# Graph attention: the bounds of the spans made on GpSimd, and a new order of VectorE's work in odd heads

**Profiler page.** The page is one execution under the profiler, slowest core; times in us unless marked ns, Lnnn a source line. Parts: engine busy times, 40 slices in busy tenths (PEclk is TensorE's granted clock), DMA queues, the critical chain, the costliest instruction groups (busy, mean ns, idle before and its releaser), DMA issues. The chain is left out here.

```text
span 2220.7 us, 43460 instructions
## 1 busy us (share of the span) xinstructions
PE 1847.6 (83%) x16094; PEld 1415.3 (64%) x16095; DVE 1751.0 (79%) x1831; ACT 1195.8 (54%) x2209; POOL 115.0 (5%) x225
## 2 busy tenths in 40 slices
PE   3666666799778888888888888894899999899997
PEld 2666665344467666676667666674688888755655
DVE  5999998000589999999999999976688888677276
ACT  1566665000586767767777677765666666500201
POOL 4000000100000000000000000000000000011010
PEclk9999999899999999999999999986899999999999
DMA  4789998999043144413442144324355555299193
GB/s 113 217 250 250 251 250 243 252 272 272 17 120 73 51 120 120 120 27 95 120 120 63 58 120 120 91 62 89 89 119 118 118 118 148 91 383 394 64 409 149
DMA packets 482577, 341.91 MB, mean 154 GB/s; under 512 B 322696, under 2 KB 474528, under 8 KB 475856
## 3 DMA queue, kind: packets, MB, share of 16 engines
q1 hardware_dynamic: 476864, 337.05, 54.7%
q10 hardware_dynamic: 4928, 2.20, 0.4%
q0 software_dynamic: 720, 1.77, 0.3%
HBM read 214.05 MB, written 126.94 MB: 154 GB/s over the span
## 5 line engine op out<-in xcount | busy, mean ns | idle before, releaser
L1082 ACT ACTIVATE exponentials<-gr_ps,att_cols 128x256 f32<-128x256 f32 (+1 forms) x1300 | 488.6, 486 | 184.2 <-PE gr_ps L937 181.9
L937 PE MATMUL gr_ps<-ident,gr_r 128*128 128x128 f32 (+1 forms) x2500 | 377.6, 291 | 70.7 <-DVE gr_r L1289 68.8
L937 PEld LDWEIGHTS gr_ps<-ident,gr_r 128*128 128x128 f32 (+1 forms) x2500 | 283.0, 148 | 152.2 <-issue 128.8
L970 PE MATMUL gr_ps<-exponentials,heads 128*33 128x128 f32 (+1 forms) x5000 | 357.6, 276 | 14.1 <-DVE exponentials L1295 14.1
L1295 DVE SCALAR_TENSOR_TENSOR exponentials<-exponentials,gr_count_t 128x3072 f32<-128x3072 f32 (+1 forms) x104 | 341.2, 3281 | 24.8 <-ACT exponentials L1082 24.2
L1256 DVE CUSTOM_DVE_ANT_0 gr_unread<-gr_src_rows,gr_closed 128x3125 bf16<-128x3125 f32 (+1 forms) x100 | 344.3, 3443 | 14.3 <-ACT gr_src_rows L1136 13.9
L571 PE MATMUL bm_ps<-bm_hot 128*100 128x100 bf16 (+1 forms) x3168 | 221.6, 225 | 106.9 <-DVE bm_hot L522 106.9
L970 PEld LDWEIGHTS gr_ps<-exponentials,heads 128*33 128x33 f32 x5000 | 250.4, 112 | 78.2 <-issue 51.4
L571 PEld LDWEIGHTS bm_ps<-bm_hot 128*100 128x100 bf16 x3168 | 205.1, 125 | 123.5 <-DVE bm_hot L522 123.5
L605 ACT ACTIVATE bm_stage<-bm_ps 96x800 f32<-96x800 f32 x264 | 206.3, 829 | 122.6 <-PE bm_ps L571 119.6
L522 DVE TENSOR_TENSOR bm_hot<-bm_hot,near 128x2400 bf16<-128x2400 bf16 x132 | 185.8, 1408 | 18.9
(11 more groups left out here) (308 smaller groups left out, 1996.2 us busy)
## 6 DMA issues: line engine op xcount, KB each, us to landing
adjacency<-bm_stage SPq DMA_DIRECT2D x264, 300.0 KB, 3.3
count_pair<-adjacency SPq DMA_DIRECT2D x37, 1600.0 KB, 8.6
count_more<-count_by_source SPq DMA_DIRECT2D x30, 1600.0 KB, 8.5
count_by_source<-gr_count_t SPq DMA_DIRECT2D x12, 3200.0 KB, 17.2
gr_src_rows<-adjacency SPq DMA_DIRECT2D x20, 1600.0 KB, 15.1
count_pair<-count_by_source SPq DMA_DIRECT2D x20, 1600.0 KB, 8.7
count_more<-adjacency SPq DMA_DIRECT2D x13, 1600.0 KB, 8.4
gr_count_t<-adjacency SPq DMA_DIRECT2D x5, 1600.0 KB, 14.9
```

The lines of the kernel that those rows point to most:

```text
L937: last = pe.transpose(ps[:, i % RINGS, c:c + n], r[0:n, slot(g, h) + j, s * P:(s + 1) * P], k.ident[0:n, 0:n])
L970: last = pe.matmul(ps[j * PAIR:j * PAIR + C + 1, 7, 0:rows(g)], heads[:, h, s, :], e[:, s, c:c + rows(g)], start=s == 0, stop=s == NT - 1, ...
L1082: last = act.activation(e[:, s, places(g, h)], ps[:, i % RINGS, c:c + w], ACT.Exp, bias=cols[:, h, s:s + 1])
```

**Starting point.**

| what | value |
|---|---|
| time, median of three runs (lowest to highest) | 2221.52 us (2220.92 to 2224.22) |
| the profiled execution's own time, and its span | 2222.41 us, 2220.7 us |
| busy over the whole span: PE, DVE, ACT, POOL | 83%, 79%, 54%, 5% |
| `best`, L1256: one of 100, mean | 3443 ns |
| `span`, L1289: one of 100, mean | 1921 ns |
| the four small operations of `level`, L1271 to L1277, mean of one | 162 to 164 ns |
| idle before the exponentials' `weigh_first` on DVE, between 600 and 1500 us, summed over 48 | 5.2 us, ended by ACT |
| GpSimd's addition of the diagonal, L870, 128x128, of 14 listed from 560 us on up to 935.61 us, shortest and longest | 0.45 us, 2.00 us |
| GpSimd's memset of 128x150, L875 | 0.22 us |
| from one super tile's first L870 to the next's (929.68 to 1001.18 us) | 71.50 us |

**Task.**

```python
h = (x @ W).reshape(n, HEADS, C)
a_s = jnp.einsum('nhc,hc->nh', h, att_src)
a_d = jnp.einsum('nhc,hc->nh', h, att_dst)
e = jax.nn.leaky_relu(a_s[src] + a_d[dst], NEG_SLOPE)      # slope 0.2
m = jax.ops.segment_max(e, dst, num_segments=n)
p = jnp.exp(e - m[dst])
z = jax.ops.segment_sum(p, dst, num_segments=n)
alpha = p / (z[dst] + EPS_SOFTMAX)
out = jax.ops.segment_sum(h[src] * alpha[:, :, None], dst, num_segments=n)
```

**Patch.**

`level` moves from VectorE's list to GpSimd's and is written anew: five operations on tiles of 128x2x2 (the last writes 128x2x2x2), chained by four semaphore steps, in place of four. The products that it adds (minus the destination's term, and the two shifts) come ready from the projection, for which the mixed columns grow from 12 to 16 of 4 heads' terms (WIDTH 140 to 144). GpSimd does `level` for heads 2 and 3 ahead of the diagonal's additions for the next super tile, and `level` for the next heads 0 and 1 behind them. VectorE's order changes in odd heads alone: both `best` operations come first and `weigh_first` behind them, where `weigh_first` stood between the two.

```diff
+            def level(g, pair):                      # in GpSimd's block
+                w = width(g)
+                hs = slice(TWO * pair, TWO * pair + TWO)
+                at = bass.ds(g * TWO, w)
+                low, fifth, bound = (under[:, i, :, 0:w] for i in range(3))
+                minus_d = cols[:, HEADS + TWO * pair:HEADS + TWO * pair + TWO, at]
+                shifts = cols[:, 2 * HEADS:4 * HEADS, at].rearrange("p (k h) s -> p k h s", k=2)[:, :, hs]
+                done = (g * TWO + pair) * 4
+                hold(pool, bests, g * (2 * HEADS) + (TWO * w * pair + TWO * w), held_pool)
+                pool.tensor_scalar(low, best_u[:, :, 0:w], -1.25, None, ALU.mult).then_inc(small, 1)
+                hold(pool, small, done + 1, held_pool)
+                pool.tensor_tensor(low, low, minus_d, ALU.add).then_inc(small, 1)
+                hold(pool, small, done + 2, held_pool)
+                pool.tensor_scalar(fifth, low, 0.2, None, ALU.mult)
+                pool.tensor_scalar(bound, low, 0.0, 0.8, ALU.min, ALU.mult).then_inc(small, 1)
+                hold(pool, small, done + 3, held_pool)
+                pool.tensor_tensor(bound, bound, fifth, ALU.add).then_inc(small, 1)
+                hold(pool, small, done + 4, held_pool)
+                pool.tensor_tensor(bounds_u[:, :, hs, 0:w], bound.unsqueeze(1).to_broadcast([P, 2, TWO, w]), shifts, ALU.add
+                                   ).then_inc(levelled, 1)
+
+            def next_tiles(g):
+                level(g, 1)
+                super_tile(g + 1)                    # the diagonal's additions
+                level(g + 1, 0)
...
-            def level(g, pair):                      # in VectorE's block
...
-                dve.wait_ge(bests, g * (2 * HEADS) + (TWO * w * pair + TWO * w))
-                dve.tensor_tensor(top, best_u[:, :, 0:w], a_d8, ALU.add).then_inc(small, 1)
-                dve.wait_ge(small, done + 1)
-                dve.scalar_tensor_tensor(top, top, 0.2, top, ALU.mult, ALU.max).then_inc(small, 1)
-                dve.wait_ge(small, done + 2)
-                dve.scalar_tensor_tensor(floor_u[:, hs, 0:w], top, -1.25, a_d2, ALU.mult, ALU.add).then_inc(small, 1)
-                dve.wait_ge(small, done + 3)
-                dve.tensor_tensor(lift_u[:, hs, 0:w], floor_u[:, hs, 0:w], a_d8, ALU.add).then_inc(levelled, 1)
...
                     g2, h2 = next_best(g, h)
-                    if g2 is not None:
-                        best(g2, h2, 0)
-                    weigh_first(g, h)
-                    if g2 is not None:
-                        if width(g2) > 1:
-                            best(g2, h2, 1)
-                        if h2 % TWO:
-                            level(g2, h2 // TWO)
+                    best(g2, h2, 0)
+                    if not h % TWO:
+                        weigh_first(g, h)
+                    if width(g2) > 1:
+                        best(g2, h2, 1)
+                    if h % TWO:
+                        weigh_first(g, h)
```

More of the change, by code:

```diff
@@ L710, in gcn_gat_rows @@
         FLOOR = -1.0e29
-        WIDTH = D + 3 * HEADS
+        WIDTH = D + 4 * HEADS
         GROUPS = ((0, 12), (12, 20), (20, 25))
@@ L740, in gcn_gat_rows @@
         best_u = sb("gr_best_u", [P, TWO, TWO])
-        peak = sb("gr_peak", [P, TWO, TWO])
-        floor_u = sb("gr_floor_u", [P, HEADS, TWO])
-        lift_u = sb("gr_lift_u", [P, HEADS, TWO])
+        under = sb("gr_under", [P, 3, TWO, TWO])
+        bounds_u = sb("gr_bounds_u", [P, 2, HEADS, TWO])
         out_t = sb("gr_out_t", [P, P])
@@ L756, in gcn_gat_rows @@
          taken_n, stored, held, opened, levelled,
-         held_sp) = map(
+         held_sp, held_pool) = map(
             sem, ("gr_set_up", "gr_looped", "gr_masked", "gr_bests", "gr_small", "gr_ranged", "gr_turned", "gr_raised",
                   "gr_weighed", "gr_summed", "gr_drained", "gr_joined", "gr_kept", "gr_turned_n", "gr_taken_n",
-                  "gr_stored", "gr_held", "gr_opened", "gr_levelled", "gr_held_sp"))
+                  "gr_stored", "gr_held", "gr_opened", "gr_levelled", "gr_held_sp",
+                  "gr_held_pool"))
         node_stored = [sem(f"gr_node_stored{i}") for i in range(TWO)]
@@ L875, in _ @@
             pool.memset(r[:, :, N:NP], 0.0).then_inc(padded, 1)
+            pool.wait_ge(heads_out, len(GROUPS))
+            level(0, 0)
+            next_tiles(0)
             with pool.Fori(1, LAST - 1) as g:
-                super_tile(g)
-            super_tile(LAST - 1)
-            super_tile(LAST)
+                next_tiles(g)
+            next_tiles(LAST - 1)
+            level(LAST, 1)
         @block.tensor
@@ L1258, in best @@
                                          accum_out=best_u[:, h % TWO, j:j + 1]).then_inc(bests, 1)
-            def level(g, pair):
[L1261 to L1269, removed]
-                dve.wait_ge(bests, g * (2 * HEADS) + (TWO * w * pair + TWO * w))
-                dve.tensor_tensor(top, best_u[:, :, 0:w], a_d8, ALU.add).then_inc(small, 1)
-                dve.wait_ge(small, done + 1)
-                dve.scalar_tensor_tensor(top, top, 0.2, top, ALU.mult, ALU.max).then_inc(small, 1)
-                dve.wait_ge(small, done + 2)
-                dve.scalar_tensor_tensor(floor_u[:, hs, 0:w], top, -1.25, a_d2, ALU.mult, ALU.add).then_inc(small, 1)
-                dve.wait_ge(small, done + 3)
-                dve.tensor_tensor(lift_u[:, hs, 0:w], floor_u[:, hs, 0:w], a_d8, ALU.add).then_inc(levelled, 1)
             def slot_free(g, h):
@@ L1288, in span @@
                 for j in range(width(g)):
-                    last = dve.tensor_scalar(r[:, slot(g, h) + j, 0:n], src_rows[:, h, 0:n], lift_u[:, h, j:j + 1],
-                                             floor_u[:, h, j:j + 1], ALU.add, ALU.max)
+                    last = dve.tensor_scalar(r[:, slot(g, h) + j, 0:n], src_rows[:, h, 0:n], bounds_u[:, 1, h, j:j + 1],
+                                             bounds_u[:, 0, h, j:j + 1], ALU.add, ALU.max)
                 last.then_inc(ranged, 1)
@@ L1334, in _ @@
             dve.wait_ge(watt_step, 3)
-            for n, (first, factor) in enumerate(((0, 0.2), (HEADS, 0.8), (HEADS, 0.2))):
+            for n, (first, factor) in enumerate(((0, 0.2), (HEADS, -1.0), (HEADS, 0.2), (HEADS, 1.0))):
                 at = D + n * HEADS
@@ L1355, in _ @@
             best(0, 1, 1)
-            level(0, 0)
             super_tile(0)
@@ L1366, in _ @@
             best(LAST, 3, 0)
-            level(LAST, 1)
             weigh_rest(LAST, 0)
@@ L2307, in program @@
         with (nc.sbuf_tensor("heads", [P, HEADS, NT, C + 1], F32) as heads,
-              nc.sbuf_tensor("att_cols", [P, 3 * HEADS, NT], F32) as cols,
+              nc.sbuf_tensor("att_cols", [P, 4 * HEADS, NT], F32) as cols,
               nc.sbuf_tensor("exponentials", [P, NT, 2 * P], F32) as e):
```

**Estimate beforehand.** VectorE was taken to bound the attention; 0.95 + 1.3 - 0.2 - 0.5 = 1.5 us for a super tile, 18 us over 12, less 1 us, gives 17 us. Forecast: 2205 us, between 2195 and 2217 us.

**Effect.** Slower: a run takes 1.2% more time than it did.

The kernel became slower: 2249.57 us (median of 4, 2248.83 to 2252.68) against 2222.72 us for the kernel before (4 runs, 2220.92 to 2224.22), a ratio of 1.0116 with a 95% interval of 1.0102 to 1.0130. 27 us were lost where 17 us of gain were forecast. The profiled execution took 2249.6 us, its span is 2247.5 us.

What follows compares the result with a forecast made beforehand.

Steps and rivals of the forecast that it cites:

- the four small operations of `level` with their waits: After each odd head on VectorE: 1.21 us in head 1 and 1.53 us in head 3, which the change takes off.
- The GpSimd chain: The five small operations moved to GpSimd: about 0.2 us each with as much per wait, some 2 us in all.
- The second maximum behind the first: In odd heads on VectorE, the second maximum waits for the first: about 0.25 us given back.
- GpSimd's five operations have 3.35 us of `weigh_first` to hide in [...] so they fit.: Beside VectorE's first weighing in odd heads: GpSimd's operations take some 2 us and so fit in 3.35 us.
- a disturbance of VectorE of 0.1 us each time: In the attention, GpSimd's small operations disturb VectorE by 0.1 us each time, 0.2 us in the super tile's sum.
- The strongest way to the other side: GpSimd's chain takes over 4.5 us, 1 us lost for each of 25 levels: about 2240 us; slower by over 0.2%: 0.08.
- Head 2's exponentials start only when the second mask ends: At head 2's `weigh_first`, exponentials wait for the mask, which hangs on a load and GpSimd: 0.5 us of stall.
- The order of the odd heads: Both maxima stand back to back in odd heads: about 0.25 us given back, leaving 0.95 us and 1.3 us.

**Why the prediction was wrong.**

**What was right.** The kernel before is bound by VectorE in the attention, and the four small operations of `level` with their waits cost it 1.21 and 1.53 us in each super tile. In a run where VectorE made a sum with one input in place of the first weighing of odd heads, the bounds on GpSimd no longer made it wait, and a super tile took 69.10 us instead of 71.60. That is 2.50 us less: 2.74 us less 0.54 us for the two waits between maxima make 2.20, and head 1's second maximum, which an addition of GpSimd no longer lengthened from 3.42 to 3.69 us, makes most of the rest. The GpSimd chain was put at some 2 us; with VectorE idle it lasts from 611.56 to 613.61 us, 2.05 us. It has six operations and not five, but two of them do not wait for each other. The second maximum behind the first was put at 0.25 us and cost 0.27.

**The step that failed: "GpSimd's five operations have 3.35 us of `weigh_first` to hide in [...] so they fit."** The prediction compared two durations, that of the chain on GpSimd and that of VectorE's first weighing beside it, and took the engines to be independent. They are not here: VectorE's weighing reads two tensors of SBUF (its on-chip memory for tensors), and GpSimd's first operation, which reads SBUF too, did not get through until the weighing ended. This is the main cause of the measured slowdown. GpSimd's first operation of four numbers took 3.16 us beside the weighing and ended 0.09 us behind it, where it took 0.25 us beside an idle VectorE. The rest of the chain thus began when it should have been over, and VectorE idled 54.3 us in all for the bounds. When the first weighing of the odd heads was replaced by a sum of the same 3.35 us that reads one tensor (the counts are then left out there), the first operation took 0.23 us, the chain was hidden, and the kernel took 2211.37 us where the kernel before took 2224.89 us on the same chip: 0.9927 of it, where the changed kernel is at 1.0116 of the kernel before. When the old order of the odd heads was put back with the bounds left on GpSimd, so that the whole chain stood open, the kernel took 2249.76 us, 1.0126 of the kernel before: the overlap had hidden next to nothing. When the weighing was cut into two halves of 1.75 us, the first operation ended 0.09 us behind the first half and the second 0.07 us behind the second half.

The Trainium skill states this rule in "SBUF — State Buffer", section "Who interferes with whom": a VectorE instruction with two SBUF inputs contends with a GpSimd instruction that reads SBUF, as the second input comes through an interface that both share, and the later of the two waits for the whole instruction, while a `tensor_reduce` does not contend on trn2. The traces agree with it on these two: 3.16 us beside the two-input weighing, 0.23 us beside the `tensor_reduce`. They differ from it in two waits that did not end with the VectorE instruction they began beside (8.20 and 8.99 us, in the last section).

**The trace before had shown it.** GpSimd's addition of the diagonal took between 0.45 and 2.06 us for the same 128x128 numbers. The timeline of the kernel before, VectorE and GpSimd:

```profile
998.88 3.36 DVE L1295 SCALAR_TENSOR_TENSOR exponentials<-exponentials,gr_count_t 128x3072 f32<-128x3072 f32 x1
1001.18 1.38 POOL L870 TENSOR_TENSOR count_pair<-count_pair,ident 128x128 f32 x1 [63.59 <-DMA count_pair<-adjacency]
1002.15 3.69 DVE L1256 CUSTOM_DVE_ANT_0 gr_unread<-gr_src_rows,gr_closed 128x3125 bf16<-128x3125 f32 x1
...
1006.97 3.87 DVE L1289 TENSOR_SCALAR gr_r<-gr_src_rows,gr_lift_u,gr_floor_u 128x3125 f32<-128x3125 f32 x2
1007.12 2.06 POOL L870 TENSOR_TENSOR count_pair<-count_pair,ident 128x128 f32 x1 [4.57 <-DMA count_pair<-adjacency]
```

The addition at 1001.18 us ended at 1002.56, while the weighing beside it ended at 1002.24 (998.88 + 3.36), and the maximum behind it took 3.69 us instead of 3.41. The addition at 1007.12 us ended at 1009.18, 0.3 us behind the first of the two spans that this row merges (the first took 1.91 us, 1006.97 + 1.91 = 1008.88). The table ahead of the prediction had that spread; the prediction counted only the other side of it, a disturbance of VectorE of 0.1 us each time.

The same trace, later in the kernel, bears on what it is in the weighing that holds GpSimd. There VectorE runs an operation of the maximum's kind, with one of its two inputs in PSUM and the other in SBUF, and it writes 128x1600 numbers of f32 into SBUF:

```profile
1593.87 0.29 POOL L1492 COPY ar_left<-ar_qn 128x128 f32 x1 [13.55 <-PE ar_ps L1548]
1594.00 1.82 DVE L1805 CUSTOM_DVE_ANT_0 ar_p<-ar_ps,ar_closed 128x1600 f32<-128x1600 f32 x1
```

GpSimd's copy of 128x128 numbers between two tensors of SBUF took 0.29 us each of 25 times, 21 of them beside this operation, and the operation took 1.81 to 1.83 us in all 50 places, beside a copy or not. So a large tensor written to SBUF is not enough by itself; with both inputs in SBUF the maximum was lengthened from 3.41 to 3.69 us. In almost all of these places the copy began first, so they show best that VectorE did not have to wait; at 1580.03 us both began together, and neither took longer.

**"The strongest way to the other side": a chain of over 4.5 us, 2240 us.** In kind this is what happened: the chain took 3.16 us for its first operation and then 2 us more, 5.2 us from the maxima on, and at some 2.2 us for a super tile it cost 27 us. The prediction gave no reason why the chain should be long, and a slower kernel a chance of 0.08; a reason stood in the spread just named. Its sum was also off: 1 us for each of 25 levels, on top of 2222 us, makes 2247 us and not 2240.

**"Head 2's exponentials start only when the second mask ends", 0.5 us of stall.** This did not matter in the changed kernel, as VectorE itself came late. With the sum in place of the weighing, most super tiles took the same 69.1 us without a stall of this kind, and in two places there was a far larger one: 7.83 us each, as GpSimd's addition of the diagonal was held 8.20 and 8.99 us and the mask behind it waited.

**The order of the odd heads.** The prediction took it to cost no more than the back-to-back maxima. With the new order alone and the bounds left on VectorE the kernel took 2225.70 us, 1.0008 (0.9997 to 1.0020) of the kernel before.

**What to carry to other kernels.**

Before work is moved to GpSimd to run beside VectorE, look at what VectorE runs there: beside the weighing, with two SBUF tensors as inputs, a dependent chain on GpSimd advanced by one link for each operation of VectorE, however short its links were. Two inputs are not the only case: the span, with one tensor of 128x3125 and two columns as inputs, held GpSimd's addition in the same way. In a trace this shows as a short GpSimd operation whose duration varies and whose end follows VectorE's by about 0.1 to 0.3 us; read the ends, not the means. And compare what the chain costs on either engine: here four operations on VectorE cost 1.2 to 1.5 us of its time, six on GpSimd 2.54 us in the open.

**What the hardware showed beyond that.**

- The span held GpSimd too, though it reads a single large tensor. In the changed kernel eleven additions of the diagonal that began beside the first of two spans took 2.00 us each, where 0.45 us is usual, and ended 0.3 us behind that span. The sum that stood in place of the weighing in one run also reads a single tensor of about this size, and it held nothing: twelve additions beside it took 0.45 to 0.46 us each. They differ in what they write (128x3125 and 128x12 numbers), and the span takes 1.91 us where the sum takes 3.35; what decides is not shown.
- The maximum (a custom operation with an f32 and a bf16 input, both in SBUF) held GpSimd as well. In the kernel with the new order alone and the bounds on VectorE, twelve additions began beside a maximum, took 1.28 to 2.04 us and ended 0.3 us behind it, as here:

```profile
1001.03 3.42 DVE L1256 CUSTOM_DVE_ANT_0 gr_unread<-gr_src_rows,gr_closed 128x3125 bf16<-128x3125 f32 x1 [0.19 <-DVE gr_best_u L1256]
1003.24 1.52 POOL L870 TENSOR_TENSOR count_pair<-count_pair,ident 128x128 f32 x1 [63.81 <-DMA count_pair<-adjacency]
```

- A boundary between two operations of VectorE does not always let GpSimd in. The second operation of the chain got through at the end of the second half weighing, but in the kernel with the sum one addition was held for 8.20 us and another for 8.99 us, the first through the rest of a span, a weighing and a maximum without a gap between them. They had begun 0.87 and 0.07 us after the start of the second of a head's two spans, and both got through when VectorE fell idle. Additions that began earlier, beside the first span, ended within 0.5 us of its end, and so did one that began 0.06 us after the start of the second. What decides it is not shown; it wasn't tried.
- Time in which GpSimd is held counts as busy on the page: 217.7 us after against 115.0 us before. 24 first operations of 3.16 us make 76 us of that, though where nothing holds them they take 0.23 to 0.25 us each.
